# Output bias added by GpSimd to the copied projection, all squares from that sum, one output tile by ScalarE

## What was changed

In all groups but the last two the bias product is left out, and GpSimd adds an fp32 copy of the bias to the copied projection in place, before it multiplies by the norm scale. ScalarE squares all three tiles from that sum at the end of the step, in place of one from PSUM in the middle and two from the copy at the end. ScalarE writes output tile 0 of group c - 4 in the middle of the step, before it copies the projection, and GpSimd writes tiles 1 and 2 alone. Setup has one more copy on VectorE.

```diff
@@ TensorE @@
             def project(g, dst):
-                if g == 0:
+                biased = g >= NEXT_LAST
+                if biased:
                     pe.wait_ge(s_bias, 1)
...
-                pe.matmul(dst, ones_b[:, :], bias_o[:, None, :].broadcast_to([P, TILES, D]), start=True, stop=False,
-                          skip_group_check=True)
+                if biased:
+                    pe.matmul(dst, ones_b[:, :], bias_o[:, None, :].broadcast_to([P, TILES, D]), start=True, stop=False,
+                              skip_group_check=True)
                 for j in range(TILES):
-                    mm = pe.matmul(dst[:, j, :], oT[g % GROUPS][:, P * j:P * j + P], w_of["o"], start=False,
+                    mm = pe.matmul(dst[:, j, :], oT[g % GROUPS][:, P * j:P * j + P], w_of["o"], start=not biased,
                                    stop=True, skip_group_check=True)
@@ ScalarE, in the loop over c, e = c - 2 @@
                 if ahead:
                     copy_x(a)
+                if 0 <= c - 4 < LAST - 4:
+                    normalise_out(c - 4, (0,)).then_inc(s_y0, 1)
                 if 0 <= e:
-                    act.wait_ge(s_ops, e + 1)
-                    square(e, o_ps, (0,))
                     copy_projected(e)
                 if new:
                     exp_k(n)
...
                 if 0 <= e:
-                    act.wait_ge(s_oc, e + 1)
-                    square(e, oc[e % GROUPS], (1, 2)).then_inc(s_osq, 1)
+                    act.wait_ge(s_ob, e + 1)
+                    square(e, oc[e % GROUPS], range(TILES)).then_inc(s_osq, 1)
@@ VectorE @@
                 dve.tensor_copy(scale[:, :], row_ps["ns"])
+                dve.tensor_copy(bias_f[:, :], row_ps["o"])
...
                     dve.wait_ge(s_y, g - GROUPS + 1)
+                    dve.wait_ge(s_y0, g - GROUPS + 1)
@@ GpSimd @@
-            def scale_projected(g):
+            def bias_and_scale(g):
                 r = g % GROUPS
                 pool.wait_ge(s_oc, g + 1)
+                pool.tensor_tensor(oc[r][:, :, :], oc[r][:, :, :], bias_f[:, None, :].broadcast_to([P, TILES, D]),
+                                   ALU.add).then_inc(s_ob, 1)
+                pool.wait_ge(s_ob, g + 1)
...
-                        normalise_out(f, range(TILES)).then_inc(s_y, 1)
+                        normalise_out(f, (1, 2)).then_inc(s_y, 1)
                 if 2 <= c:
-                    scale_projected(c - 2)
+                    bias_and_scale(c - 2)
```

More of the change, by code:

```diff
@@ L95, in build @@
         base = sb("base", [P, 1])
+        bias_f = sb("bias_f", [P, D])
         all_ones = sb("all_ones", [P, P])
@@ L200, in build @@
         s_inter = sem("earlier_chunks_added")
+        s_ob, s_y0 = sem("bias_added"), sem("y_first_tile")
         s_vc, s_qfirst = sem("v_copied"), sem("first_q_blocks")
@@ L255, in store @@
                 sp.wait_ge(s_y, g + 1)
+                sp.wait_ge(s_y0, g + 1)
                 for half in (0, 1):
@@ L667, in copy_projected, with normalise_out @@
                 act.activation(oc[g % GROUPS][:, :, :], o_ps, ACT.Copy).then_inc(s_oc, 1)
-            def normalise_out(g):
+            def normalise_out(g, tiles):
                 r = g % GROUPS
@@ L672, in normalise_out, with normalise_last @@
                 act.wait_ge(s_out[r], 32 * (g // GROUPS))
-                for j in range(TILES):
+                for j in tiles:
                     ins = act.activation(y[r][:, j, :], h2[r][:, j, :], ACT.Identity, scale=sc2[r][:, j:j + 1],
                                          bias=rn2[r][:, 1, j:j + 1])
-                ins.then_inc(s_y, 1)
+                return ins
+            def normalise_last(g):
+                normalise_out(g, (1, 2)).then_inc(s_y, 1)
+                normalise_out(g, (0,)).then_inc(s_y0, 1)
             exp_q(0)
@@ L714, in _ @@
                 if 0 <= e:
-                    act.wait_ge(s_oc, e + 1)
-                    square(e, oc[e % GROUPS], (1, 2)).then_inc(s_osq, 1)
+                    act.wait_ge(s_ob, e + 1)
+                    square(e, oc[e % GROUPS], range(TILES)).then_inc(s_osq, 1)
             copy_turned(NEXT_LAST)
-            normalise_out(LAST - 4)
+            normalise_last(LAST - 4)
             act.wait_ge(s_osq, NEXT_LAST)
@@ L721, in _ @@
             square(NEXT_LAST, o_ps, range(TILES)).then_inc(s_osq, 1)
-            normalise_out(LAST - 3)
+            normalise_last(LAST - 3)
             act.wait_ge(s_osq, NEXT_LAST + 1)
@@ L725, in _ @@
             square(LAST, o_last, range(TILES)).then_inc(s_osq, 1)
-            normalise_out(LAST - 2)
+            normalise_last(LAST - 2)
             for g in (NEXT_LAST, LAST):
```

## The program it belongs to

```python
out = (num / den).reshape(Bsz, Lsz, D)
out = out @ out_w.T + out_b
rnorm = rsqrt(mean(out * out, axis=-1, keepdims=True) + EPS_NORM)
attn = out * rnorm * norm_scale
...
h = h + attn
h = h + layernorm(h)     # (the feed-forward part adds nothing to its input here)
```

## Baseline

| | |
|---|---|
| time, median of 3 | 251.08 us |
| the profiled execution's own time / its span | 252.37 / 250.6 us |
| TensorE (PE) busy | 228.1 us, 91% |
| VectorE (DVE) busy | 187.9 us, 75% |
| GpSimd (POOL) busy | 165.8 us, 66% |
| ScalarE (ACT) busy | 163.3 us, 65% |
| chain that ended last | PE 83%, ACT 6%, POOL 2%, DVE 2%, DMA 2% |
| GpSimd idle until VectorE's ve (L1055) | 50.3 us in 24 waits |
| mean granted TensorE clock | 0.986 |

### One profiled run, no edit

The page is one execution under the profiler, slowest core; times in us unless marked ns, Lnnn a source line. Parts: engine busy times, 40 slices in busy tenths (PEclk is TensorE's granted clock), DMA queues, the critical chain, the costliest instruction groups (busy, mean ns, idle before and its releaser), DMA issues.

```text
span 250.6 us, 13782 instructions
## 1 busy us (share of the span) xinstructions
PE 228.1 (91%) x5750; PEld 171.6 (68%) x5750; DVE 187.9 (75%) x847; ACT 163.3 (65%) x474; POOL 165.8 (66%) x311
## 2 busy tenths in 40 slices
PE   3697899999999999999999999999999999998810
PEld 1354576878687777867787786878777677767710
DVE  2566776657879788887888878797888878686791
ACT  2305656677767677776767777676787667675742
POOL 7044322363877887797788778777877877855564
PEclk9999999999999999999999999999999999999995
DMA  4900221112122133212312222231232112111024
GB/s 151 285 12 5 80 66 47 41 51 68 35 68 81 51 83 83 70 55 77 96 52 71 77 70 65 76 82 60 60 89 74 58 45 59 55 42 44 13 56 94
DMA packets 26306, 17.20 MB, mean 69 GB/s; under 512 B 3458, under 2 KB 25602, under 8 KB 26244
## 3 DMA queue, kind: packets, MB, share of 16 engines
q1 hardware_dynamic: 25828, 16.12, 23.1%
q10 hardware_dynamic: 416, 0.20, 0.3%
HBM read 6.47 MB, written 4.72 MB: 45 GB/s over the span
## 4 chain that ended last, share of the span: by engine, by line
PE 83%; ACT 6%; POOL 2%; DVE 2%; DMA 2%; issue 1%; SPq 1%; POOLq 0%; DVEq 0%; ACTq 0%
PE bankVS L361 14%; PE bankN L417 13%; PE bankX L506 8%; PE bankX L513 7%; PE bankVS L472 6%; PE bankST L439 5%; PE bankX L483 4%; PE bankVS L496 4%; PE bankX L537 3%; PE bankVS L366 3%; PE bankN L402 3%; PE bankVS L454 2%; DMA wts<-in_weights 2%; PE bankVS L469 2%; ACT sq L624 2%
## 5 line engine op out<-in xcount | busy, mean ns | idle before, releaser
L620 ACT ACTIVATE A<-bankVS 128x512 f32<-128x512 f32 x72 | 43.0, 598 | 28.5 <-PE bankVS L366 25.7
L1055 POOL TENSOR_TENSOR rn<-ve,minus_half 128x3 f32<-128x3 f32 x24 | 22.6, 943 | 50.3 <-DVE ve L806 50.3
L361 PE MATMUL bankVS<-qbd,k 64*64 64x256 f32 x576 | 45.4, 385 | 0.0
L417 PE MATMUL bankN<-vp,A 64*64 64x17 f32 x2304 | 41.1, 206 | 0.0
L417 PEld LDWEIGHTS bankN<-vp,A 64*64 64x64 f32 x2304 | 39.4, 135 | 2.0
L813 DVE TENSOR_TENSOR S<-bankST,cst 128x136 f32<-128x136 f32 x64 | 18.9, 296 | 20.2 <-PE bankST L439 20.0
L1060 POOL TENSOR_SCALAR xn<-h,rn 128x128 f32<-128x128 f32 x72 | 32.3, 461 | 2.5
L796 DVE BATCH_NORM_STATS2 stat<-h 128x6 f32<-128x128 f32 x144 | 32.1, 277 | 0.1
L1069 POOL TENSOR_TENSOR tt<-oc,scale 128x384 f32<-128x384 f32 x22 | 22.3, 1013 | 14.9 <-ACT oc L667 14.9
L1048 POOL TENSOR_SCALAR y<-h,sc,rn 128x128 f32<-128x128 f32 x59 | 29.2, 508 | 2.1
L1032 POOL TENSOR_TENSOR rr<-ms,minus_half 128x3 f32<-128x3 f32 x24 | 20.5, 854 | 6.8 <-DVE ms L852 6.8
(11 more groups left out here) (133 smaller groups left out, 521.5 us busy)
## 6 DMA issues: line engine op xcount, KB each, us to landing
qbd<-q SPq DMA_DIRECT2D x92, 48.0 KB, 1.9
result<-y SPq DMA_DIRECT2D x46, 96.0 KB, 2.3
h<-in_txt SPq DMA_DIRECT2D x32, 96.0 KB, 2.9
h<-in_txt SPq DMA_DIRECT2D x16, 64.0 KB, 2.8
pix<-in_patches SPq DMA_DIRECT2D x1, 512.0 KB, 7.2
h<-himg SPq DMA_DIRECT2D x7, 64.0 KB, 1.9
pix<-in_patches SPq DMA_DIRECT2D x1, 384.0 KB, 4.6
wts<-in_weights SPq DMA_DIRECT2D x1, 324.0 KB, 5.0
```

The costliest lines, as they stand in the source:

```text
L361: pe.matmul(sc_ps[C * half:C * half + C, hh, :], k[r][ch, x0:x0 + C], qbd[r][ch, :, x0:x0 + C], start=True, stop=False, skip_group_check=True)
L417: mm = pe.matmul(nd_ps[rows_of(half, hh), half, c0:c0 + W1E], A[j][tok, hh, h4, :], vp[r][tok, j, HB * hh + h4, :], start=False, stop=(j = ...
L620: act.activation(A[j][:, :, :, :].rearrange("p b h l -> p b (h l)"), sc_ps, ACT.Relu).then_inc(s_A, 1)
```

## On the chip

Slower: a run takes 2.6% more time than it did.

The kernel after the change takes 257.74 us (median of 4 runs, 257.36 to 257.95) against 251.09 us before (4 runs, 250.69 to 251.77): a ratio of 1.0255, 95% interval 1.0219 to 1.0292. That is 6.65 us more; 3.4 us had been forecast, and 257.74 lies above the range.

What follows compares the result with a forecast made beforehand. TensorE, busy 91% of the span, was taken to set the pace. Third square 0.29 us, less 0.07 for the bias product and 0.05 for slack: 251.1 + 20 x 0.17 = 254.5 us, range 251.6 to 256.5.

Steps and rivals of the forecast that it cites:

- this route: End of each step on ScalarE: a third square ahead of oT and ktok puts TensorE's product q 0.29 us later.
- the credit for the bias product: TensorE, ahead of product k: of the 0.17 us bias product only some 0.07 us a step gained, 1.5 us in all.
- The discount of 0.05 us a step for slack in the weight loads: TensorE at product q: part of the third square's delay may hide in weight-load slack, so 0.05 us off a step.
- the last groups unchanged: End of the kernel: the last two groups keep their bias product, so the end is as before.
- off the path: GpSimd trades an output tile (about 0.5 us) for the bias addition (about 1.0 us), ready long before the squares.
- The output tile on ScalarE: Middle of the step, before the copy of oc: takes about as long as the early square it replaces.
- The rival: ktok wait only a tie, third square absorbed in ScalarE's waits, TensorE regains 3.7 us: 247.4 us; chance of faster 0.11.

## Looking back

### Why the direction was right and the size was not

**What costs the time.** ScalarE's square of tile 0 was moved from the middle of the step to its end, behind the exponential of the decay and ahead of the copies oT and ktok that ScalarE makes of TensorE's results. TensorE's product q, which writes to the bank that ktok is copied from, waits for ktok. That makes the step 9.03 us in place of 8.74, 0.29 us longer, 5.8 of the 6.65 us over 20 steps. With this square alone moved in the kernel before, the step was 9.03 us and the wait of q's matmuls for ktok 5.4 us in total, the same as with the whole change (the kernel took 259.18 us, in timed runs at a granted clock of 0.970 against the trace's 0.986; why it was lower is open). With the square of tile 0 in the kernel after put ahead of the exponential, where ScalarE idles 0.51 us waiting for VectorE, the step was 8.74 us and the kernel took 250.95 us against 251.36 before the change. The forecast named this route and sized the square at 0.29 us, and both stood.

**The step that failed: the credit for the bias product.** TensorE's product k writes to bankX, which ScalarE empties by its copy xT of the next group's turned input, and k waits for that copy. The forecast allowed 0.07 us of gain in each step for the bias product left out ahead of it, since k's first matmul stood at 120.14 and xT would have let it go at about 120.07. The gain is nil: with the bias product alone left out the kernel took 251.00 us (ratio 0.9991, 0.9952 to 1.0030) with a step of 8.74 us. The mistake lies in the row that was read. The wait stands ahead of k's weight load and not only of its first matmul, although the weights (wf) have long been there, and the load started at 120.07, 0.05 us after xT was ready at 120.02, already in the kernel before. TensorE was at the end of the projection, until 120.31, while that load was under way, which hid 0.24 us of it. Without the bias product the load goes as late as ever (121.52 in the kernel after, with xT ready at 121.47), and the projection ends at 121.59, so that only 0.07 us is hidden: k takes 0.84 us in the chain where it took 0.68, just the 0.16 us of the bias product. When k was moved behind the scores that follow it, the same omission shortened the step by 0.135 us on average and by 0.16 in 18 of 20 steps, so it was the load behind this wait that took the gain. In "Perfetto Trace Analysis", section "Identifying the Most-Contended Engine", the Trainium skill warns that the busy share of matmuls is no good measure of how near TensorE is to its limit, since pipelined matmuls look smaller in a trace than they are. That the busy share misleads the traces bear out: TensorE was busy for 91% of the span, and taking 3.7 us of its work away brought nothing in the loop; whether for the reason that the Trainium skill gives, no run here tested.

**The discount of 0.05 us a step for slack in the weight loads was wrong.** The forecast took it off the 0.29 us for a third square ahead of ktok. There was none: from the start of ScalarE's exponential to q it was 1.62 us (122.84 to 124.46) and is 1.90 (124.29 to 126.19). In the kernel before q's weight load already started 0.05 us after the end of ktok in every one of the 20 steps, behind idle time of 0.11 to 0.28 us, so q was waiting and every further delay of ktok was passed on whole. The chain's 83% for TensorE did not show that. These two credits, 0.12 us in each of 20 steps, are 2.4 us of the 3.2 us missed.

**The end is not quite as before.** The forecast held the last groups unchanged. From the last of the 20 steps' q to the end the trace has 30.4 us in place of 30.0. With the square alone moved it was 30.3: TensorE's idle time ahead of the next product that reads ktok grew there from 0.70 to 1.01 us (0.99 in the kernel after); with the bias product alone left out it was 29.8. In the loop's last step GpSimd's addition ran from 238.35 to 239.35 and ScalarE's squares waited 0.39 us for it; with the addition left out of the kernel after the stretch was 30.1 us. Loop and end together make 6.2 us. The remaining 0.5 us stays open: the first of the 20 steps began anywhere from 42.8 to 45.8 us in the traces, and in that of the kernel after it began 0.86 us earlier than in that of the kernel before.

**What held.** GpSimd's addition is off the path in the loop: without it the step stayed at 9.03 us (the kernel took 256.75 us), since the sum was there at 123.31 and the squares began at 124.42. GpSimd still idles 0.44 us in that step before VectorE's statistics reach it. The Trainium skill, in "Perfetto Trace Analysis", section "Optimizing Scalar/DVE Operations", says that GpSimd and VectorE share a read port of SBUF, so that moving operations between the two might not help. Here GpSimd's added work slowed VectorE by nothing that shows: VectorE's sums of tt and h took 356 ns each on average, against 373 before, and its statistics 280 against 277. Its small eu (L891, L902 in the kernel after) rose from 189 to 232 ns, but it took 232 with the addition left out too. The output tile on ScalarE is also harmless: it starts at 121.35, right behind xT, and with it in place the kernel with the square of tile 0 ahead of the exponential was as fast as the kernel before.

**The rival.** That TensorE's work rules the step and the wait for ktok is only a tie, which would have given 247.4 us, is refuted by both sides: omitting the product gained nothing, and delaying ktok by 0.29 us cost 0.29 us.

### What to carry to other kernels

An engine at 91% busy need not be the limit: look for an instruction that starts right after another engine's result in every step (0.05 us here), and look at the weight load, not only the matmul: here a product that waited for its PSUM bank alone had its weight load held back with it. When a small operation changes its place on an engine that works in program order, what counts is not whether the engine has idle time but whether the new place lies between a wait and the result that the pacing engine needs; the same square costs 5.8 us behind the awaited exponential and nothing ahead of it. Work taken away just ahead of a wait for another engine only lengthens that wait.

### What the runs showed of the hardware beside that

A change from large to small products costs TensorE some 0.16 us in these traces. The eight score matmuls (64 by 64 weights) take 0.59 us in the chain behind a product with 128 by 128 weights and 0.43 us behind small ones. With the product k moved from before the scores to behind them, k took 0.84 us where it had taken 0.68, though the copy it waits for had ended 0.92 us before: its weight load began only with its first matmul. And the first small matmuls behind it (L385) 0.23 us where they take 0.07 behind scores: together 0.32 of the 0.38 us by which that order lengthened the step.

The start-up varies from trace to trace. Four matmuls of the image stage, the same in both kernels, took 2.77 us in the trace of the kernel with k moved and the bias product kept, and 1.46 us in that without it, about half, with the granted clock shown as 1.00 in both:

```profile
12.41 2.77 PE L307 MATMUL bankN<-pix,w 128*128 128x384 f32 x4
```

```profile
11.88 1.46 PE L307 MATMUL bankN<-pix,w 128*128 128x384 f32 x4
```

Of the eight traces six show 2.77 us and two 1.46, those of the two kernels that differ from the kernel before by the bias product left out, in either order of k. The first of the 20 steps began anywhere between 42.8 and 45.8 us. Whether that belongs to a kernel or to an execution was not tried; it is why the steps, and not only the totals, were compared here.
